# 16-head attention in a four-part kernel: stack pieces without a chain, no zero rows, and the rows of maxima issued from ScalarE's queue

## The edit

The scores read 96 rows of the operands instead of 128, so the transfers of zeros, their buffer and the memset are gone. The six pieces of the stack no longer wait for each other: instead of the piece before, SyncE waits for the split parts, and before piece 5 for a late reader of the buffer two sequences back. TensorE waits for the three pieces of a half, one by one. The rows of maxima are issued by ScalarE. The orders of steps on all five queues, the banks, and the waits that go with them are new. For instance, "turn_back" 3, "turn_o", "out", "add" and the next layer's statistics lag three rounds behind instead of two.

```diff
@@ orders (all steps of every engine are ordered anew; two shown) @@
-C_POOL_ORDER = [(2, "keep_past", 2), (2, "keep_past", 3), (0, "deviation"), (0, "normalise"), (2, "keep_past", 5),
-                (0, "offset"), (2, "keep_past", 4), (0, "split_high"), (0, "split_low"), (2, "keep_past", 6),
-                (2, "keep_past", 7), (1, "keep_past", 0), (1, "keep_past", 1), (2, "next_deviation"),
-                (2, "next_normalise")]
-C_SYNC_ORDER = [(1, "stack", 5), (1, "max_row", 0), (0, "stack", 0), (1, "max_row", 1), (0, "stack", 1),
-                (0, "stack", 2), (1, "max_row", 2), (0, "stack", 3), (1, "max_row", 3), (0, "stack", 4)]
+C_POOL_ORDER = [(0, "deviation"), (0, "normalise"), (2, "keep_past", 0), (2, "keep_past", 1), (2, "keep_past", 2),
+                (2, "keep_past", 3), (0, "split_high"), (2, "offset"), (0, "split_low"), (2, "keep_past", 4),
+                (2, "keep_past", 5), (2, "keep_past", 7), (2, "keep_past", 6), (3, "next_deviation"),
+                (3, "next_normalise")]
+C_SYNC_ORDER = [(0, "stack", 0), (0, "stack", 1), (0, "stack", 2), (0, "stack", 5), (0, "stack", 4),
+                (0, "stack", 3)]
...
-    ZERO = sb("c_zero", [4, HALF // 2 * L], BF16)
...
-    stacked = [Step(sem("c_stacked%d" % j), n) for j, n in enumerate((160, 96, 48) * 2)]
+    stacked = [Step(sem("c_stacked%d" % j), n) for j, n in enumerate((144, 96, 48) * 2)]
...
+            def max_row(i, q):
+                if q == 0:
+                    a.wait_ge(m_split.sem, m_split.at(i, 0))
+                elif q == 3:
+                    a.wait_ge(m_split.sem, m_split.at(i, 3))
+                for c in range(2):
+                    at = KM + 2 * c
+                    a.dma_start(QS[i % 2][at:at + 2, 2 * q:2 * q + 2, :], MHL[:, q, c, :]).then_inc(m_row[q].sem, 16)
...
                 if k == 0:
                     sp.wait_ge(high_ready.sem, high_ready.at(i))
                 elif k == 1:
-                    sp.wait_ge(stacked[0].sem, stacked[0].at(i))
                     sp.wait_ge(low_ready.sem, low_ready.at(i))
-                elif k == 2:
-                    sp.wait_ge(stacked[1].sem, stacked[1].at(i))
-                elif k == 3:
-                    sp.wait_ge(stacked[2].sem, stacked[2].at(i))
-                elif k == 4:
-                    sp.wait_ge(stacked[3].sem, stacked[3].at(i))
                 elif k == 5:
-                    sp.wait_ge(stacked[4].sem, stacked[4].at(i))
-                if wanted == 0:
-                    sp.dma_start(QS[n][KM:KM + 4, slots, :].rearrange("p h t -> p (h t)"), ZERO[:])\
-                        .then_inc(stacked[k].sem, 16)
+                    if i >= 2:
+                        sp.wait_ge(t_ps.sem, t_ps.at(i - 2, 32))
...
-            def max_row(i, q):
-                sp.wait_ge(m_split.sem, m_split.at(i, q))
-                for c in range(2):
-                    at = KM + 2 * c
-                    sp.dma_start(QS[i % 2][at:at + 2, 2 * q:2 * q + 2, :], MHL[:, q, c, :]).then_inc(m_row[q].sem, 16)
...
-            pipeline(C_SYNC_ORDER, dict(stack=stack, max_row=max_row), B)
+            pipeline(C_SYNC_ORDER, dict(stack=stack), B)
...
-                q, key, at = QS[i % 2][:, pair, :], KS[i % 2], C_BANK["scores", k]
+                q, key, at = QS[i % 2][0:KM, pair, :], KS[i % 2][0:KM, :, :], C_BANK["scores", k]
...
+                elif k == 8:
+                    pe.wait_ge(stacked[0].sem, stacked[0].at(i))
+                    pe.wait_ge(stacked[1].sem, stacked[1].at(i))
+                    pe.wait_ge(stacked[2].sem, stacked[2].at(i))
...
                 elif k == 14:
-                    pe.wait_ge(stacked[5].sem, stacked[5].at(i))
-                    pe.wait_ge(max_ready.sem, max_ready.at(i, 0))
...
+                    pe.wait_ge(stacked[3].sem, stacked[3].at(i))
+                    pe.wait_ge(stacked[4].sem, stacked[4].at(i))
+                    pe.wait_ge(stacked[5].sem, stacked[5].at(i))
```

More of the change, by code:

```diff
@@ L998 @@
 VW = 32
[L1001 to L1038, removed]
@@ L1045 @@
[L1045 to L1061, removed]
@@ new lines @@
+C_TENSOR_ORDER = [(2, "shifted", 18), (2, "scores", 23), (2, "shifted", 10), (1, "scores", 8), (2, "turn_max", 2),
+                  (2, "shifted", 13), (2, "shifted", 12), (3, "turn_back", 3), (2, "shifted", 7),
+                  (2, "shifted", 16), (1, "scores", 2), (2, "shifted", 19), (1, "scores", 0), (2, "shifted", 4),
+                  (1, "project_v"), (1, "scores", 7), (0, "turn_x"), (2, "shifted", 14), (1, "scores", 4),
+                  (2, "turn_max", 3), (0, "project", 0), (1, "scores", 6), (1, "scores", 1), (2, "shifted", 15),
+                  (2, "shifted", 11), (1, "scores", 14), (0, "project", 1), (2, "values", 0), (1, "scores", 3),
+                  (2, "shifted", 27), (2, "shifted", 17), (1, "scores", 10), (2, "shifted", 29), (3, "turn_o"),
+                  (2, "turn_back", 0), (2, "shifted", 22), (2, "shifted", 20), (2, "shifted", 26),
+                  (1, "scores", 11), (1, "scores", 9), (2, "shifted", 25), (2, "values", 1), (1, "scores", 20),
+                  (2, "shifted", 23), (1, "scores", 5), (2, "shifted", 34), (2, "shifted", 36),
+                  (2, "turn_back", 1), (2, "shifted", 39), (1, "turn_max", 1), (2, "shifted", 37),
+                  (1, "scores", 17), (2, "shifted", 24), (1, "scores", 19), (2, "shifted", 28), (2, "shifted", 35),
+                  (1, "scores", 18), (2, "shifted", 21), (1, "scores", 15), (3, "out"), (1, "turn_max", 0),
+                  (2, "shifted", 31), (1, "scores", 12), (2, "shifted", 38), (1, "scores", 13), (2, "shifted", 33),
+                  (1, "scores", 16), (2, "shifted", 30), (2, "values", 2), (1, "scores", 21), (2, "shifted", 32),
+                  (1, "shifted", 8), (1, "scores", 22), (1, "shifted", 2), (1, "shifted", 0), (1, "shifted", 9),
+                  (1, "shifted", 1), (1, "shifted", 3), (1, "shifted", 6), (2, "turn_back", 2), (1, "shifted", 5),
+                  (2, "values", 3)]
@@ new lines @@
+C_VECTOR_ORDER = [(0, "stats"), (2, "maxima", 23), (2, "split_max", 2), (1, "maxima", 8), (3, "divide", 3),
+                  (1, "maxima", 2), (1, "maxima", 0), (1, "maxima", 7), (1, "maxima", 4), (2, "split_max", 3),
+                  (1, "maxima", 6), (1, "maxima", 1), (1, "maxima", 14), (1, "maxima", 3), (1, "maxima", 10),
+                  (2, "divide", 0), (1, "maxima", 11), (1, "maxima", 9), (1, "maxima", 20), (1, "maxima", 5),
+                  (2, "divide", 1), (1, "split_max", 1), (1, "maxima", 17), (1, "maxima", 19), (1, "maxima", 18),
+                  (1, "maxima", 15), (1, "split_max", 0), (1, "maxima", 12), (1, "maxima", 13), (3, "add"),
+                  (1, "maxima", 16), (1, "maxima", 21), (1, "maxima", 22), (3, "next_stats"), (2, "divide", 2)]
@@ new lines @@
+C_SCALAR_ORDER = [(2, "exponentials", 0), (2, "exponentials", 18), (3, "take_out", 3), (2, "exponentials", 13),
+                  (2, "exponentials", 10), (2, "exponentials", 12), (2, "exponentials", 7),
+                  (2, "exponentials", 16), (2, "exponentials", 4), (1, "take_v"), (2, "exponentials", 19),
+                  (0, "turned"), (2, "exponentials", 14), (2, "max_row", 2), (0, "take_qk", 0), (2, "max_row", 3),
+                  (2, "exponentials", 11), (2, "exponentials", 15), (0, "take_qk", 1), (2, "take_out", 0),
+                  (2, "exponentials", 27), (2, "exponentials", 17), (2, "exponentials", 29), (3, "turned_out"),
+                  (2, "exponentials", 22), (2, "exponentials", 20), (2, "exponentials", 25),
+                  (2, "exponentials", 26), (2, "take_out", 1), (2, "exponentials", 23), (2, "exponentials", 34),
+                  (2, "exponentials", 36), (2, "exponentials", 39), (2, "exponentials", 37),
+                  (2, "exponentials", 24), (2, "exponentials", 28), (2, "exponentials", 35),
+                  (2, "exponentials", 21), (2, "exponentials", 31), (2, "exponentials", 38), (1, "max_row", 0),
+                  (2, "exponentials", 33), (2, "exponentials", 30), (1, "max_row", 1), (2, "take_out", 2),
+                  (2, "exponentials", 32), (1, "exponentials", 8), (1, "exponentials", 2), (1, "exponentials", 9),
+                  (1, "exponentials", 1), (1, "exponentials", 6), (1, "exponentials", 3), (1, "exponentials", 5)]
@@ new lines @@
+C_BANK = {("shifted", 18): 3, ("scores", 23): 1, ("shifted", 10): 6, ("scores", 8): 4, ("turn_max", 2): 7,
+        ("shifted", 13): 5, ("shifted", 12): 3, ("turn_back", 3): 2, ("shifted", 7): 1, ("shifted", 16): 0,
+        ("scores", 2): 5, ("shifted", 19): 4, ("scores", 0): 6, ("shifted", 4): 2, ("project_v",): 3,
+        ("scores", 7): 0, ("turn_x",): 2, ("shifted", 14): 5, ("scores", 4): 6, ("turn_max", 3): 3,
+        ("project", 0): 2, ("scores", 6): 0, ("scores", 1): 4, ("shifted", 15): 6, ("shifted", 11): 7,
+        ("scores", 14): 3, ("project", 1): 2, ("values", 0): 0, ("scores", 3): 4, ("shifted", 27): 7,
```

(180 more changed lines are left out.)

217 lines of the change are left out of this document (66 added, 151 removed).

## The computation

```python
    B, S, E = hidden_states.shape            # 8, 512, 128
    qkv = hidden_states @ w_attn.T + b_attn
    q, k, v = jnp.split(qkv, 3, axis=-1)     # 16 heads, D = 8
    w = jnp.einsum('bhnd,bhmd->bhnm', q, k) * jax.lax.rsqrt(float(D))
    mask = jnp.tril(jnp.ones((S, S), dtype=jnp.float32))
    w = jnp.where(mask > 0, w, NEG)
    w = jax.nn.softmax(w, axis=-1)
    attn = jnp.einsum('bhnm,bhmd->bhnd', w, v)
    attn = attn.transpose(0, 2, 1, 3).reshape(B, S, E)
    return attn @ w_proj.T + b_proj
```

## Baseline

| | |
|---|---|
| median of three runs | 1717.43 us |
| the profiled execution | 1714.61 us (span 1712.9 us) |
| the whole span: PE, DVE, ACT, POOL busy | 1338.3, 1180.6, 884.3, 1057.1 us |
| 560 to 600 us: PE busy, granted clock | 11.12 of 40 us, 0.63 |
| 600 to 640 us | 30.55 of 40 us, 0.86 |
| 680 to 720 us | 35.64 of 40 us, 0.97 |
| 800 to 840 us | 34.58 of 40 us, 0.96 |
| 920 to 960 us | 33.15 of 40 us, 1.00 |

### Its profile

One profiled execution on the slowest core, in us unless ns is written; L12 is line 12 of the kernel. 1 busy time (PEld: TensorE's weight loads), 2 busy tenths in 40 slices (PEclk: granted clock), 3 DMA queues, 4 the chain that ended last, 5 costly groups with the idle time before them and its releaser, 6 DMA issues. The chain is left out here.

```text
span 1712.9 us, 38179 instructions
## 1 busy us (share of the span) xinstructions
PE 1338.3 (78%) x15421; PEld 923.1 (54%) x15421; DVE 1180.6 (69%) x2766; ACT 884.3 (52%) x1543; POOL 1057.1 (62%) x1070
## 2 busy tenths in 40 slices
PE   2788788344552378888889569999999999999986
PEld 1566556223432245555555236666666666666664
DVE  2888888598885266776777256777777777777753
ACT  2666565123231045665656345666666666666652
POOL 3888876154445244564564377777777777777760
PEclk8799899667776689999999889999999999999999
DMA  3000000000000111111110200000000000000000
GB/s 105 1 1 1 1 1 1 0 0 0 0 0 2 38 36 37 38 38 38 38 37 16 81 2 5 5 6 5 5 6 5 6 5 5 11 11 11 12 11 23
DMA packets 34775, 27.66 MB, mean 16 GB/s; under 512 B 15025, under 2 KB 32626, under 8 KB 34610
## 3 DMA queue, kind: packets, MB, share of 16 engines
q1 hardware_dynamic: 34610, 25.34, 4.8%
HBM read 8.02 MB, written 2.10 MB: 6 GB/s over the span
## 5 line engine op out<-in xcount | busy, mean ns | idle before, releaser
L2087 POOL TENSOR_TENSOR d_ss<-d_ss,mhalf 128x16 f32<-128x16 f32 x64 | 187.6, 2931 | 5.3
L1347 ACT ACTIVATE c_pt<-banks 128x512 f32<-128x512 f32 x256 | 141.7, 603 | 66.8 <-PE banks L1640 66.5
L1542 PE MATMUL banks<-c_ks,c_qs 128*128 128x384 bf16 (+3 forms) x512 | 123.1, 315 | 61.6 <-DMA c_qs<-c_part 57.6
L2092 POOL TENSOR_TENSOR d_qa<-d_qa,d_qb 128x1024 f32<-128x1024 f32 x64 | 150.5, 2362 | 0.0
L1479 POOL TENSOR_SCALAR_AFFINE_SELECT c_pt<-c_pt 128x384 f32<-128x384 f32 x128 | 66.7, 521 | 131.4 <-ACT c_pt L1347 131.4
L2279 PE MATMUL banks<-d_wq,d_ht 128*128 128x512 f32 x256 | 128.8, 628 | 16.5 <-DVE d_qb L1968 9.6
L431 POOL TENSOR_TENSOR a_yh<-a_yh,a_tp 128x511 f32<-128x511 f32 (+2 forms) x96 | 115.9, 1213 | 20.3 <-ACT a_tp L483 15.1
L2098 POOL TENSOR_TENSOR d_qn<-d_qa,d_ss 128x1024 f32<-128x1024 f32 x64 | 121.7, 1902 | 2.3
L1206 DVE TENSOR_REDUCE c_mx<-banks 128x2 f32<-128x1024 f32 x64 | 78.1, 1221 | 64.7 <-PE banks L1543 63.7
L2164 ACT ACTIVATE d_sq<-banks 128x1024 f32<-128x1024 f32 x64 | 65.6, 1025 | 104.1 <-PE banks L2279 104.1
L1979 DVE TENSOR_REDUCE d_ss<-d_sq 128x16 f32<-128x1024 f32 x64 | 77.7, 1215 | 47.6 <-ACT d_sq L2164 47.6
(11 more groups left out here) (295 smaller groups left out, 4219.7 us busy)
## 6 DMA issues: line engine op xcount, KB each, us to landing
c_qs<-c_part SPq DMA_DIRECT2D x96, 64.0 KB
c_ks<-c_part SPq DMA_DIRECT2D x192, 32.0 KB
out<-x SPq DMA_DIRECT2D x8, 256.0 KB, 2.6
d_hs<-y SPq DMA_DIRECT2D x64, 31.8 KB
d_w<-in_d_w SPq DMA_DIRECT2D x2, 857.0 KB, 10.3
d_wq<-in_d_wq SPq DMA_DIRECT2D x2, 832.0 KB, 6.3
c_qs<-c_mhl SPq DMA_DIRECT2D x64, 4.0 KB
d_hs<-y SPq DMA_DIRECT2D x48, 0.2 KB
```

The costliest lines, as they stand in the source:

```text
L1347: last = a.activation(PT[:, slot, block_at:block_at + 512], banks[:, at, :], ACT.Exp)
L1542: pe.matmul(to, q[:, t * P:(t + 1) * P], key[:, 2 * pair + j, 0:(t + 1) * P], start=True, stop=False)
L2087: p.tensor_tensor(SS[:, 2, t, :], SS[:, 1, t, :], g["mhalf"][:, 0:2 * H2], ALU.pow)\
L2092: p.tensor_tensor(QA[:, t % 2, :], QA[:, t % 2, :], QB[:, t % 2, :], ALU.add)\
```

## A guess before measuring

TensorE was taken to set the attention part's pace. Stack waits saving 18 to 24 us and the start 3 us, less 5 us for the tail and 4 us for bunching, made about 15 us less: 1702 us, range 1685 to 1720.

## On the chip

New time over old: 0.9707, so faster.

The changed kernel took 1667.11 us (median of four runs, 1662.22 to 1669.07) against 1716.64 us before (median of four): the ratio is 0.9707, with a 95% interval of 0.9684 to 0.9729. That is 49.5 us less, over three times the 15 us of the forecast, and outside its range. The profiled execution has a span of 1665.3 us, 47.6 us less than before.

The account below looks back on a forecast made before the run.

Parts of the forecast that it names:

- TensorE has little slack besides one wait: Attention part: TensorE sets the pace, busy 35.6 to 37.5 of 40 us, its one wait being 57.6 us for stacked operands.
- Half to two thirds of these 37.0 us come back, 18 to 24 us, since TensorE then meets bank and buffer waits instead: Scores' waits for the later sequences' stacks: 18 to 24 of 37.0 us saved, other waits of TensorE taking their place.
- The sum: Whole kernel: gains and costs in the attention part together give about 15 us less, 1702 us.
- the start: Start of the attention part: 3 us gained from two chained landings.
- SyncE's queue is under pressure by its load, 28 us or more of issuing in a round of 44: Stack transfers on SyncE: 28 us or more of issuing per period of about 44 us; the change takes 5 us off.
- ScalarE's issuing stands in front of exponentials: ScalarE's queue: 5 us of issuing maxima per sequence, to about 31 of 44 us, before exponentials whose banks TensorE needs.
- the new orders cost 4 us: Orders of steps in the attention part: the new ones can bring bunching, costing 4 us.
- the longer tail 5 us: End of the attention part: a sequence's tail moves one round later, with nothing overlapping at the end, costing 5 us.
- The way to the other side: ScalarE's maxima late or holding exponentials: eight periods each 1 us longer, tail adds 5, 1730 us; chance of slower 0.18.

## Review

### Why the prediction was too small

The forecast was 1702 us with a range of 1685 to 1720; measured were 1667.11 us. The direction and the place were right, the size was not. The cause comes first; behind it each step of the forecast stands in bold, with what the runs showed.

**The cause: the chain between the six pieces of a stack, inside a loop that goes round once for each sequence.** SyncE issued each piece only when the one before it had landed (the chain), and a stack had to land before the scores; in TensorE's order the projection of the next sequence stands right behind those scores; GpSimd splits it, and only then may the next stack start. So each microsecond between a stack's first issue and its last landing lengthened the round. Taking the chain alone out of the kernel before brought it from 1719.31 to 1682.42 us (ratio 0.9779), three quarters of the whole gain; putting the chain alone back into the changed kernel raised it to 1746.71 us. In the rounds read, a stack and the time from its end to the next start were 34.9 and 8.9 us in the kernel before, 34.4 and 9.6 us with only the maxima moved, and 30.8 and 9.2 us with only the chain gone: the second part stays, and the round follows the first. In the changed kernel a stack takes 25.2 us, SyncE then waits for 12.6 us, and TensorE itself is the limit, busy 39.7 to 39.96 of 40 us from 680 to 840 us. From the first stack's start to the eighth's it was 313.7 us and is 262.4 us.

**TensorE has little slack besides one wait.** Right: it was the wait of the scores for the stack, 57.6 us in all, 37.0 us of it after the first. This is where most of the time came from. But that TensorE sets the pace was only true of the changed kernel; before, the loop did.

**Half to two thirds of these 37.0 us come back, 18 to 24 us, since TensorE then meets bank and buffer waits instead.** This step failed and is the main part of the miss. Of the 37.0 us 31.7 came back: after the first wait the scores of the changed kernel wait 5.3 us for the stack. The new waits in their place are small: for the blocks that GpSimd masks TensorE waits 7.1 us, 5.7 us of them behind 860 us, against 2.8 us before. And a second wait, of the shifted scores for the rows of maxima, 9.0 us in the kernel before, was no term of the sum and is gone. It stayed with only the chain taken out (8.3 us) and is not in the list once the same kernel also has the maxima sent by ScalarE. With the chain still there its going was worth little: the kernel with only the maxima moved lost this wait too, and took 0.4% less.

**The sum.** The forecast had 21 us from the stack waits and 3 us from the start, less 5 us for a longer end and 4 us for the new orders: 15 us. In the traces the gain of this part is 46.3 us: 37.9 us of TensorE's idle time from the first scores to the last shifted ones (56.7 to 18.8 us), 3.9 us of its busy time, and 4.5 us at the start. The 37.9 us already include the longer end, so they stand against 12 us of the forecast.

**The clock was no term of the sum.** The forecast took the windows with 35.6 to 37.5 us of work as full clock; the granted clock there was 0.99 and 0.96. In the kernel before the stalls also cost clock. The view of windows of the kernel before, 2 us each (columns as for the other windows: PE, PEld, DVE, ACT, POOL busy; granted clock, DMA share, GB/s):

```profile
711.00:713.00 2.00, 2.00 (x18) 1.30 (x16) 1.53 (x3) 1.77 (x4) 0.00 (x0) 1.00 0.05 16
713.00:715.00 2.00, 0.15 (x2) 0.00 (x0) 1.29 (x2) 0.89 (x2) 1.05 (x3) 1.00 0.12 40
715.00:717.00 2.00, 0.91 (x8) 0.65 (x9) 0.16 (x1) 0.00 (x0) 0.44 (x2) 1.00 0.09 29
717.00:719.00 2.00, 2.00 (x13) 1.90 (x11) 1.67 (x2) 1.09 (x2) 0.55 (x2) 0.57 0.19 57
719.00:721.00 2.00, 2.00 (x11) 1.21 (x10) 1.47 (x5) 1.08 (x3) 0.93 (x3) 0.58 0.16 53
721.00:723.00 2.00, 2.00 (x22) 0.98 (x24) 1.57 (x7) 1.47 (x4) 1.27 (x2) 1.00 0.22 72
```

After 4 us with 1.06 us of work, the granted clock is 0.57 to 0.58, near the lower of its two levels (1.2 of 2.4 GHz), for the next 4 us, and back at 1.00 after them. Over the attention rounds TensorE was busy 3.9 us longer in the kernel before than in the changed one for the same work (316.9 against 313.0 us). Such stretches fit that, but no run changed the clock alone, so the size is not shown to be the clock's. The Trainium skill's page "TensorE: Matmul & The Clock Gate", section "Part 1: The HAM clock gate", says that the throttled state is the default and that activity releases it; this trace agrees, with the fall to 0.57 behind the stall.

**SyncE's queue is under pressure by its load, 28 us or more of issuing in a round of 44.** Half right. Issuing counts as part of the stack's length, but the queue's load was not the limit: with the maxima moved to ScalarE and the chain kept, SyncE's queue stood 67.5 us in waits for the next split, 9.6 us a round, and the kernel took 1713.93 us, 0.4% less. The eight issues of maxima a sequence had mostly stood in the gaps of the chain, which in that run came to 1.7 us each. Without the chain, sending the maxima from ScalarE and dropping the zero rows together bring another 13 us (1682.42 to 1669.61 us). How that divides between them wasn't tried.

**ScalarE's issuing stands in front of exponentials, the new orders cost 4 us, the longer tail 5 us.** ScalarE's 5 us a sequence cost nothing that shows: in the changed kernel TensorE waits for its exponentials under 3 us in all. (Its load was put at 31 of 44 us; 25 of 40 us and 5 us of issuing make 32 to 33.) The tail is longer, by 8.1 us (20.9 to 29.0 us from the last scores to the last shifted ones), but the new orders give about 5 us back in the rounds: the old orders with the new ways of sending took 1669.61 us, ratio 0.9703, against 0.9707 for the change. So the new orders as a whole bring nothing that can be measured, though they are the largest part of the diff. The start brought 4.5 us, where 3 had been counted.

**The way to the other side** (late maxima and held exponentials, 1730 us) did not come. Late maxima cost much only in the runs where SyncE sends them in the new orders: with nothing else put back TensorE waited 25.8 us for them, and the kernel took 1706.48 us.

### What to carry to other kernels

Where an engine waits for a transfer, follow what stands behind that wait in the engine's order: if the producer of the *next* transfer is there, the wait closes a loop, and all of the time from first issue to last landing counts once a round as long as no engine is full, however much slack the queue shows. Take the landings out of such a loop first (here five links a sequence, up to 1.7 us each): let the pieces go out back to back, and let the consumer wait for all of them. The Trainium skill says as much on its page "DMA: Bandwidth & Descriptors", section "Rules for kernel authors": issue early, do other work, wait late; the run with the chain alone removed agrees, with 37 us. And when a wait is the only large one of a nearly full engine, count most of it (here 31.7 of 37.0 us came back), look what the smaller waits and the clock add, and cap the gain only by a limit that the rows show.

### What the runs showed of the hardware

A wait of SyncE for its own last transfers of 32 to 64 KB cost 1.7 us at each link beyond the issuing, where nothing else was issued between the pieces (67.7 us in 40 links, and 69.3 us in 40 in another kernel).

The same eight transfers of 4 KB a sequence were worth 5 us or 39 us when moved from SyncE to ScalarE, by what they hold up behind them: 1718.85 to 1713.93 us with the chain kept in the old orders, 1706.48 against 1667.11 us in the new ones. The page "DMA: Bandwidth & Descriptors" of the Trainium skill, section "Issuing engines are not separate DMA queues", says that a second issuing engine saves only the sequencer's time to initiate a DMA, usually small beside the DMA itself. The first pair agrees; in the second pair SyncE had waited 54.1 us for maxima to be ready, and TensorE 25.8 us for the rows to land; both waits are gone from the changed kernel, so the measured 39 us decide.

A stretch of 4 us with only 1.06 us of work was followed by 4 us at a granted clock of 0.57 instead of 1.00. The changed kernel with the chain put back, whose scores waited 7.9 us in the round read, and the one with the maxima back on SyncE, with a wait of 3.7 us a round for them, ran most of their rounds at a granted clock of 0.91 on average.
